# Loading the first two groups' x from a copy without pad elements in a gated recurrence on 8 cores

**Profiler page.** The page is one execution under the profiler, slowest core; times in us unless marked ns, Lnnn a source line. Parts: engine busy times, 40 slices in busy tenths (PEclk is TensorE's granted clock), DMA queues, the critical chain, the costliest instruction groups (busy, mean ns, idle before and its releaser), DMA issues.

```text
span 142.5 us, 1920 instructions; the slowest of 8 cores (141.2 to 142.5 us)
## 1 busy us (share of the span) xinstructions
PE 135.6 (95%) x586; PEld 109.1 (77%) x586; DVE 118.0 (83%) x106; ACT 85.3 (60%) x96; POOL 25.4 (18%) x40
## 2 busy tenths in 40 slices
PE   6998999999999999999999999999999999999960
PEld 2385888888888888888888888888888888888840
DVE  0517956699799699799899879879999999999894
ACT  3218669999999999987969859858711320000000
POOL 7100041006015025022040030020022202242000
PEclk9999999999999999999999999999999999999999
DMA  3999917995999998999518237317008989999923
GB/s 66 232 204 342 318 35 241 262 338 92 164 204 234 165 230 184 184 213 234 151 66 141 100 70 139 148 9 141 7 0 132 166 82 86 160 137 160 188 90 140
DMA packets 7066, 22.29 MB, mean 156 GB/s; under 512 B 1040, under 2 KB 1552, under 8 KB 6288
## 3 DMA queue, kind: packets, MB, share of 16 engines
q0 software_dynamic: 3024, 13.69, 53.7%
q1 hardware_dynamic: 4032, 8.48, 18.3%
HBM read 14.77 MB, written 7.40 MB: 156 GB/s over the span
## 4 chain that ended last, share of the span: by engine, by line
PE 86%; DMA 6%; DVE 2%; issue 2%; SPq 1%; ACT 1%; DVEq 1%; ACTq 0%
PE logits L772 27%; PE logits L770 27%; PE logits L771 27%; PE logits L731 6%; DMA x_tile<-x_rows_dram 6%; DVE retain L589 1%; DVE retain L635 1%; DVEq L59 0%; ACT wg_high L381 0%; ACT x_high L358 0%; DVE x_tile L635 0%; SPq L231 0%; SPq L241 0%; SPq L242 0%; SPq L239 0%
## 5 line engine op out<-in xcount | busy, mean ns | idle before, releaser
L770 PE MATMUL logits<-x_high,wg_high 128*128 128x512 f32 x108 | 42.0, 389 | 0.0
L771 PE MATMUL logits<-x_low,wg_high 128*128 128x512 f32 x108 | 42.0, 389 | 0.0
L772 PE MATMUL logits<-x_high,wg_low 128*128 128x512 f32 x108 | 42.0, 389 | 0.0
L770 PE MATMUL logits<-x_high,wc_high 128*128 128x512 f32 x64 | 24.9, 389 | 0.0
L771 PE MATMUL logits<-x_low,wc_high 128*128 128x512 f32 x64 | 24.9, 389 | 0.0
L772 PE MATMUL logits<-x_high,wc_low 128*128 128x512 f32 x64 | 24.9, 389 | 0.0
L772 PEld LDWEIGHTS logits<-x_high,wg_low 128*128 128x128 f32 x108 | 20.3, 188 | 4.2
L771 PEld LDWEIGHTS logits<-x_low,wg_high 128*128 128x128 f32 x108 | 20.3, 188 | 4.2
L770 PEld LDWEIGHTS logits<-x_high,wg_high 128*128 128x128 f32 x108 | 20.3, 188 | 4.1
L543 DVE TENSOR_TENSOR_SCAN state<-retain,start_at 128x1032 f32<-128x1032 f32 x8 | 18.5, 2307 | 2.9 <-ACT retain L406 2.9
L553 DVE TENSOR_TENSOR_SCAN total<-retain,ones_at 128x516 f32<-128x516 f32 x16 | 19.4, 1215 | 0.0
(11 more groups left out here) (59 smaller groups left out, 161.8 us busy)
## 6 DMA issues: line engine op xcount, KB each, us to landing
state<-x_rows_dram POOLq DMA_DIRECT2D x8, 516.0 KB, 6.6
out_dram<-state SPq DMA_DIRECT2D x6, 516.0 KB, 5.0
x_high<-x_dram POOLq DMA_DIRECT2D x2, 1024.0 KB, 9.1
x_low<-x_dram POOLq DMA_DIRECT2D x2, 1024.0 KB, 10.8
weight<-w_gates_dram SPq DMA_DIRECT2D x7, 256.0 KB, 7.2
out_dram<-state POOLq DMA_DIRECT2D x3, 516.0 KB, 7.0
x_tile<-x_rows_dram SPq DMA_DIRECT2D x4, 258.0 KB, 8.1
state<-x_rows_dram SPq DMA_DIRECT2D x2, 516.0 KB, 7.5
```

The lines of the kernel that those rows point to most:

```text
L770: nc.tensor.matmul(bank[:, :], high, xh, start=c == 0, stop=False)
L771: nc.tensor.matmul(bank[:, :], high, xl, start=False, stop=False)
L772: done = nc.tensor.matmul(bank[:, :], low, xh, start=False, stop=c == KC - 1)
```

**Old kernel.**

- time, median of 3 runs: 145.26 us (144.3 to 163.7)
- the profiled execution's own time: 144.12 us
- its span, first to last instruction, slowest core: 142.5 us
- spans of the eight cores: 141.2 to 142.5 us
- PE busy: 135.6 us (95%)
- DVE, ACT, POOL busy: 118.0, 85.3, 25.4 us
- granted TensorE clock: 1.0 on the slowest core, 0.991 to 1.0 on all
- DMA moved: 22.29 MB in 7066 packets

**Reference program.**

```python
f = sigmoid(x @ W_f.T + b_f);  i = sigmoid(x @ W_i.T + b_i)     # x is (128 batches, 128 steps, 512)
s = f + i + 1e-8;  f, i = f / s, i / s
info = i * (x @ W_h.T + b_h)
log_p = cumsum(log(f + 1e-8), axis=steps)
scaling = exp(log_p[last] - log_p shifted by one step)
out = x + cumsum(scaling * info, axis=steps) + exp(log_p) * cond
```

**Modification.** A fourth copy of x, `x_early`, holds the first two groups without pads. The four loads of group 1 bring rows of 2048 bytes (2064 before) and the two loads of group 2 rows of 4096 bytes (4128 before). The splits read plain rows of 128 steps. GpSimd sets the pads of `state[:, 2:4]` to zero once group 2 is split, and VectorE waits for that ahead of the first two candidates' pairs.

```diff
             for c in range(KC):
-                sp.dma_start(x_tile[:, c, :], x_rows[0, :, c, :]).then_inc(first_x_loaded[c], 16)
+                sp.dma_start(x_tile[:, c, 0:TOK], x_early[0, :, c * TOK : (c + 1) * TOK]).then_inc(first_x_loaded[c], 16)
...
                 sp.dma_start(
-                    second_x(i), flat(x_rows[1, :, 2 * i : 2 * i + 2, :])
+                    second_x(i), x_early[1, :, 2 * i * TOK : 2 * (i + 1) * TOK]
                 ).then_inc(second_x_loaded[i], 16)
...
                 add_x(k)
+                if k == 0:
+                    pool.wait_ge(x_low_ready, KC + 2)
+                    nc.gpsimd.memset(
+                        state[:, 2:4, :, :].rearrange("p k j (b s) -> p (k j b) s", s=PAD)[:, :, 0:1], 0.0
+                    ).then_inc(pads_ready, 1)
...
             def split_high(c):
                 act.wait_ge(first_x_loaded[c], 16)
-                nc.scalar.copy(steps(x_high[:, 0, c, :]), behind_pads(x_tile[:, c, :])).then_inc(x_high_ready, 1)
+                nc.scalar.copy(steps(x_high[:, 0, c, :]), steps(x_tile[:, c, 0:TOK])).then_inc(x_high_ready, 1)
...
                 nc.vector.tensor_tensor(
-                    second_half(x_low, i), behind_pads(second_x(i)), second_half(x_high.bitcast(F32), i),
+                    second_half(x_low, i), steps(second_x(i)), second_half(x_high.bitcast(F32), i),
...
             def info_slot_freed(k):
+                if k < 2:
+                    dve.wait_ge(pads_ready, 1)
                 if k >= 4:
...
+        dram("x_early", (2, P, KC * TOK)),
         dram("x", (LATE_W, P, KC * TOK)),
```

More of the change, by code:

```diff
@@ L54, with build @@
 assert TIME == P and TOK == 512 and KC == HC == GB == 4 and DIM == HIDDEN
-def build(nc, x, x_rows, w_gates, w_cand, bias_in, cond_in, out, out_last):
+def build(nc, x_early, x, x_rows, w_gates, w_cand, bias_in, cond_in, out, out_last):
     ctx = ExitStack()
@@ L118, in build @@
         start_ready = sem("start_ready")
+        pads_ready = sem("pads_ready")
         first_x_high = sem("first_x_high")
@@ L203, in second_x @@
         def second_x(i):
-            return flat(state[:, 2 + i, :, :])
+            return flat(state[:, 2 + i, :, :])[:, 0 : 2 * TOK]
         def second_half(t, i):
@@ L367, in split_second @@
                 nc.scalar.copy(
-                    second_half(x_high, 0), behind_pads(second_x(0))
+                    second_half(x_high, 0), steps(second_x(0))
                 ).then_inc(x_high_ready, 1)
@@ L471, in first_high @@
                 nc.vector.tensor_copy(
-                    steps(x_high[:, 0, 0, :]), behind_pads(x_tile[:, 0, :])
+                    steps(x_high[:, 0, 0, :]), steps(x_tile[:, 0, 0:TOK])
                 ).then_inc(first_x_high, 1)
@@ L480, in first_low @@
                 nc.vector.tensor_tensor(
-                    steps(x_low[:, 0, c, :]), behind_pads(x_tile[:, c, :]),
+                    steps(x_low[:, 0, c, :]), steps(x_tile[:, c, 0:TOK]),
                     steps(x_high.bitcast(F32)[:, 0, c, :]), ALU.subtract,
@@ L489, in second_high @@
                 nc.vector.tensor_copy(
-                    second_half(x_high, 1), behind_pads(second_x(1))
+                    second_half(x_high, 1), steps(second_x(1))
                 ).then_inc(x_high_ready, 1)
@@ L822 @@
     rows = np.pad(xs, [(0, 0)] * 5 + [(1, 0)]).reshape(CORES, GROUPS, P, KC, ROW)
+    early = np.ascontiguousarray(xs[:, :2]).reshape(CORES, 2, P, KC * TOK)
     late = np.ascontiguousarray(xs[:, 2:]).reshape(CORES, LATE_W, P, KC * TOK)
@@ L835 @@
         {
-            "x_dram": late[k], "x_rows_dram": rows[k], "w_gates_dram": gates, "w_cand_dram": cand,
+            "x_early_dram": early[k], "x_dram": late[k], "x_rows_dram": rows[k], "w_gates_dram": gates, "w_cand_dram": cand,
             "bias_dram": bias, "cond_dram": conds[k],
```

**After the run.** New time over old: 1.027, so slower.

| | before | after |
|---|---|---|
| time, median | 145.23 us (6 runs) | 148.88 us (6 runs) |
| ratio | | 1.027 (95% interval 1.0224 to 1.0316) |
| the profiled execution's own time | 144.12 us | 147.93 us |
| its span, slowest core | 142.5 us | 146.2 us |
| spans of the eight cores | 141.2 to 142.5 us | 142.2 to 146.2 us |

The change made the kernel slower by 2.7%.

The account below looks back on a forecast made before the run. The prediction took TensorE to bound the kernel; the profiled 144.1 us less 0.3 us gave 143.8 us, and as the measured median stood somewhat higher, 144.0 us was likeliest, range 143.1 to 145.4 us.

Parts of the forecast that it names:

- The bound at TensorE: Whole kernel: TensorE busy 95% of the span at full clock; only its start waits count, at most about 1.0 us of 142.5.
- The sum of what was to be won: Start of the kernel: 0.2 to 0.5 us of the second chunk's 0.7 us wait; 144.1 us less 0.3 is 143.8.
- the rounder rows: Loads of groups 1 and 2, under 1% fewer bytes: landing tenths of a microsecond earlier moves the second chunk's chain along.
- The strongest way to slower: Loads of x: 8192-byte rows read in 2048-byte pieces served less evenly; chunks 1 us later give about 145.2 us.
- The memset of pads and its wait: GpSimd: memset costs about 0.1 us, more than 60 us before its result is used, so the new wait is free.

**Why the prediction was wrong.**

**The main cause.** The 128 rows of a load of group 1's x, one for each partition, lie 8192 bytes apart in the new copy (its pitch), where they lay 8256 apart. The first of these loads, the first in the queue, comes in late: on the slowest core the first cast starts at 6.91 us instead of 4.95. The kernel ends 3.65 us later (148.88 against 145.23 us, ratio 1.027). With the new copy padded to 8256 bytes per partition and nothing else altered, the ratio to the kernel before was 0.999 (0.9929 to 1.0051); with the 8192 bytes kept and the old row size of 2064 bytes, it was 1.026 (1.018 to 1.034). The two together name the pitch and clear the row size. The Trainium skill, "DMA: Bandwidth & Descriptors", section "Latency and other measured facts", tells of copies of [128 partitions x 16 KiB] that ran at 207 GB/s with a row pitch of 512 KiB, at 164 with 2 MiB and at 103 with 4 MiB, and at 214 once 4 KiB were added to the pitch of 4 MiB; it calls the aliasing of memory channels an inference. The direction agrees with this case, but the sizes don't: here a pitch of 8 KiB was enough, and 64 bytes of padding cured it, where the page has 192 bytes as too few at 4 MiB. The measurement decides.

**The bound at TensorE: right.** The forecast was that only TensorE's waits at the start count. The first product after the start's special order is 3.8 us late (24.33 against 20.54 us) and the span is 3.7 us longer, so the whole loss is made in the start.

**The sum of what was to be won: wrong in sign.** The forecast reckoned bytes: under 1% fewer, so the loads some tenths of a microsecond earlier. The bytes were never the price. With the smaller rows at the old pitch of 8256 bytes the time did not differ from the kernel before (ratio 0.999, 0.9929 to 1.0051), so the bytes saved won nothing that can be measured either. That is the step that failed: "if the rounder rows land some tenths of a microsecond earlier". The first of them landed about 2 us later on the slowest core, by their pitch.

**The strongest way to slower: the right mechanism, at the wrong place and far too small.** The forecast feared rows of 8192 bytes read unevenly. It laid a delay of 1 us on the second chunk of x, which lands at 10.82 us, came to about 145.2 us, and gave 2% to a slowing of over 2%. The delay struck the first chunk instead, which the forecast let come only earlier, and was 1.96 us there. Two more terms were left out. First, what waits in the queue behind the first x is late as well: the first weights are cast at 8.00 us instead of 5.21, and the first product starts at 8.54 instead of 5.76, 2.8 us later. Second, TensorE works at half rate. On the slowest core it was idle for 2.27 us and again 0.59 us, and ten products took 4.41 us where they had taken 2.48 us, 1.9 us more; TensorE's busy time on the slowest core grew by as much, from 135.6 to 137.5 us. From these 4.7 us goes the wait ahead of the second chunk that the late start hides, which is 0.8 us in the old timeline (the products that start at 10.51 us are followed by the next at 12.26 and would at full rate be followed at 11.42). That leaves 3.9 us, and the rows show 3.8.

**The half rate.** It came in two ways. On five of the eight cores (1, 2, 4, 6 and 7) all warm-ups, which are products on constants ahead of the first x, ran at half rate and so did the first products: full rate came only at about 10 to 13 us, where in the kernel before every core had it by 7 us. Core 6 of the changed kernel, with its first wait and first product:

```profile
6.06 1.01 PE L735 MATMUL logits<-ripple 128*128 128x512 bf16 x2 [1.39 <-DMA x_tile<-x_early_dram]
6.85 1.19 PE L740 MATMUL logits<-x_high,wg_high 128*128 128x512 f32 x2
```

The profile's granted clock doesn't show this: core 2 of the change has 1.00 from 8 to 12 us, while pairs of products there follow each other every 0.85 us, 0.43 us for one. The Trainium skill, "TensorE: Matmul & The Clock Gate", section "Seeing it yourself", warns that the clock's events in a trace aren't always to be trusted, and this trace agrees.

Core 0 had reached full rate and then fell. It waited for 1.37 and 0.41 us, started its products at 6.94 us and ended at 144.3 us. Its windows show the granted clock at 0.50 of full speed, the lower level of 1.2 GHz, for three microseconds:

```profile
7.50:8.00 0.50, 0.50 (x3) 0.46 (x2) 0.29 (x1) 0.12 (x1) 0.00 (x0) 0.74 0.94 258
8.00:9.00 1.00, 1.00 (x4) 0.72 (x3) 0.41 (x1) 1.00 (x2) 0.00 (x0) 0.50 1.00 133
9.00:10.00 1.00, 1.00 (x4) 0.81 (x3) 1.00 (x3) 0.70 (x2) 0.00 (x0) 0.50 0.88 78
10.00:11.00 1.00, 1.00 (x3) 0.79 (x3) 0.50 (x1) 0.00 (x0) 0.00 (x0) 0.50 0.83 178
11.00:12.00 1.00, 1.00 (x5) 0.79 (x4) 0.00 (x0) 0.23 (x1) 0.00 (x0) 0.92 1.21 379
```

The columns are the stretch, its length, busy us of PE, PEld, DVE, ACT and POOL, the granted clock, the DMA share and GB/s. Core 5, which waited for 0.97 and 0.57 us and started its products at 6.73 us, ran them at 0.23 us each and ended at 142.4 us. Against it core 0 lost 1.9 us and core 6 (143.9 us) 1.5 us, of which their later starts make 0.2 and 0.1 us.

The length of the idle time alone does not sort the cores: core 6 was idle for 1.39 us in all and ran at half rate, core 5 for 1.54 us and ran at full rate. With 12 warm-ups ahead of the wait in place of 6, one core was idle for 1.89 us in all and kept full rate, while another, idle for 1.36 and 0.72 us, fell to half rate. The kernel took 148.26 us with them, so they did not cover the delay.

**The memset of pads and its wait: right as free.** The forecast put 0.1 us on the memset; it took 0.48 us of GpSimd, at 36.2 us, and nothing waited for it. With group 1 loaded from the padded copy and only group 2 and its pads as changed, the ratio was 0.995 (0.9885 to 1.0013).

**What stays open.** How the pitch acts in the memory. That banks or channels collide is an inference, as no run saw the path, and the address at which each tensor begins is in no trace and was not varied by itself. Nor is it known which loads suffer. On core 2 the later chunks at the same pitch came in beside the weights at 391 GB/s from 8 to 10 us, but on cores 0, 3, 5 and 6 the loads of that stretch moved only 81 to 105 GB/s (174 to 304 on all cores before); group 2's loads, 4096 bytes of a row at that pitch, cost no time. Whether it matters that the first load is alone in the queue, or that eight cores start it together, was not told apart. And what decides whether a core's TensorE runs at half rate after such a wait is open.

**What to carry to other kernels.**

Taking pads out of a tensor changes the pitch of its rows as well as their size; look at what the pitch becomes, above all for the load that the first product waits for. Here 8192 bytes was bad, and 8256 bytes or each load in one piece was not; no other pitch was measured, so try a small padding or one piece where a first load comes in late. A delay at the start is to be priced through the queue (what was issued behind it) and through the rate at which TensorE works after its wait, which here nearly doubled 2 us. To tell the size of rows from their pitch, vary them apart: the two kernels that did so settled this case.

**What the runs showed of the hardware.**

- A load of 256 KB in rows of 2048 bytes at a pitch of 8192 bytes, first in the queue, was there at 5.53 to 6.91 us over the eight cores; at a pitch of 8256 at 4.00 to 4.60 us in one execution and 3.96 to 5.19 in another; in one piece at 3.76 to 4.41 us. Rows of 2064 bytes at 8192 came at 5.06 to 7.63 us.
- The landing at the bad pitch scatters between cores and executions: in the one with added warm-ups it went from 4.86 us on one core to 8.36 us on another.
- At the pitch of 8192 bytes the cores were served unequally from 8 to 10 us: four moved 339 to 391 GB/s and four 81 to 105, where all had moved 174 to 304 in the kernel before.
- Six warm-ups ahead of a late first x did not keep TensorE at full rate: six of the eight cores of the change ran products at 0.43 us each until between about 10 and 13 us. Core 0, once at full rate, was granted 0.50 from 8 to 11 us, and ended 1.9 us behind core 5, which had started 0.2 us earlier and kept full rate.
- Idle times do not sort these cases: 1.39 us in all (core 6 of the change) and 1.78 us (core 0) went with half rate, 1.54 us (core 5) and, with 12 warm-ups, 1.89 us with full rate.
